# Attention and feed-forward on one core: a projection moved into the second feed-forward group, and the steps of the norms in another order

## The diff under test

The projection of the last pair but one (`end.step(-1)`) no longer runs ahead of group 0 but in group 1, between its first gate and up product and the down projection of group 0; it writes the two PSUM banks called `late` (4 and 5) in place of `side` (5 and 6). Its `norm_o` moves from the last pair to the end of VectorE's group 0, its `add_y` to group 1. TensorE waits for that addition in group 1, not in group 0. In the last pair the second norms of groups 0 and 1 are made at other steps of the sums: the rstd of group 0 goes ahead of `add_x` of group 1, its apply from step 12 to 9, the statistics of group 1 from step 10 to 11. In the groups the first norm of group g+2 (statistics on VectorE, rstd on GpSimd) goes ahead of the second norm of group g+1, and `add_x1` of group g-1 goes ahead of `second_apply` of group g+1.

```diff
 # GpSimd, last pair
                         if last and done == 7:
                             add_x(g0)
                         if last and done == 8:
+                            rstd_of(g0, 1, False)
+                        if last and done == 9:
                             add_x(g1)
-                        if last and done == 10:
-                            rstd_of(g0, 1, False)
 # GpSimd, group
             def group(g, has):
+                if has(2):
+                    rstd_of(g.step(2), 0, True)
                 if has(1) and g.number != 0:
                     rstd_of(g.step(1), 1, False)
                 if has(2):
-                    rstd_of(g.step(2), 0, True)
                     add_x(g.step(2))
 # TensorE, group
                 if has(0):
                     gate_up(g, 0)
+                if g.number == 1:
+                    pe.wait_ge(h_ready, g.times(HB))
+                    project_o(end.step(-1), late)
...
                 if g.number == 0:
                     pe.wait_ge(o_kept, 2 * PAIRS)
+                if g.number == 1:
                     pe.wait_ge(y_added, LAST)
...
             turn(Pair(pe, 0, 0))
-            project_o(end.step(-1), side)
             over_groups(pe, group)
 # VectorE, last pair
                         if done == 7:
                             second_stats(g0)
+                        if done == 9:
+                            second_apply(g0)
                         if done == 10:
                             invert(q)
+                        if done == 11:
                             second_stats(g1)
-                        if done == 12:
-                            second_apply(g0)
-                        if done == 13:
-                            norm_o(q)
 # VectorE, group
+                if has(2) and g.number != 4:
+                    first_norm(g.step(2))
                 if has(1) and g.number != 0:
                     second_stats(g.step(1))
-                if has(2) and g.number != 4:
-                    first_norm(g.step(2))
                 if has(0):
                     hidden(g, 0)
-                if g.number == 0:
-                    add_y(end.step(-1), side)
+                if g.number == 1:
+                    add_y(end.step(-1), late)
                 if g.number == 4:
                     add_y(end, late)
                     dve.wait_ge(y_added, PAIRS)
                     first_norm(g.step(2))
+                if has(-1):
+                    add_x1(g.step(-1))
                 if has(1):
                     second_apply(g.step(1))
-                if has(-1):
-                    add_x1(g.step(-1))
                 if has(-1):
                     third_stats(g.step(-1))
                 if has(0):
                     hidden(g, 1)
                 if has(0):
                     hidden(g, 2)
+                if g.number == 0:
+                    norm_o(end.step(-1))
```

## The program it belongs to

```python
q, k, v = split_heads(x @ w_q), split_heads(x @ w_k), split_heads(x @ w_v)
attn = softmax(einsum('bnqd,bnkd->bnqk', q, k) * 64 ** -0.5)
o = einsum('bnqk,bnkd->bnqd', attn, v)                    # heads joined: 1024 columns
y = o @ w_proj + b_proj + x
y = (y - mean(y)) * rsqrt(var(y) + 1e-6) * ln_gamma + ln_beta   # first norm
x = layernorm(x + y)                                      # second norm, eps 1e-5
h = silu(x @ wg.T) * (x @ wu.T)                           # int weights / 127
x = layernorm(x + h @ wd.T)                               # third norm, eps 1e-5
```

## Baseline

| | before |
|---|---|
| time, median of 3 runs | 1388.55 us (1384.79 to 1388.83) |
| profiled execution, its time | 1387.39 us |
| profiled execution, span | 1385.5 us |
| busy, TensorE / VectorE / ScalarE / GpSimd | 1322.4 / 1030.1 / 816.1 / 1200.8 us |
| share of the span | 95% / 74% / 59% / 87% |
| mean granted TensorE clock | 0.985 |

### Profiler output for the unedited kernel

The page is one execution under the profiler, slowest core; times in us unless marked ns, Lnnn a source line. Parts: engine busy times, 40 slices in busy tenths (PEclk is TensorE's granted clock), DMA queues, the critical chain, the costliest instruction groups (busy, mean ns, idle before and its releaser), DMA issues.

```text
span 1385.5 us, 23701 instructions
## 1 busy us (share of the span) xinstructions
PE 1322.4 (95%) x9481; PEld 574.9 (41%) x9481; DVE 1030.1 (74%) x1048; ACT 816.1 (59%) x911; POOL 1200.8 (87%) x566
## 2 busy tenths in 40 slices
PE   3799999999999999999999999999999999998786
PEld 2234434444444443444444444344444444432454
DVE  5767777777787777777778777777777877776774
ACT  3355566665566556666556655666655665556344
POOL 6299999999999999999999999999999999999563
PEclk9799999999999999999999999999999999999899
DMA  4000000000000000010000000010000000000011
GB/s 150 7 9 24 24 24 24 14 28 24 24 24 24 25 24 24 24 32 10 24 24 24 24 25 24 24 40 17 10 25 24 24 24 24 19 19 17 2 39 38
DMA packets 44013, 35.79 MB, mean 26 GB/s; under 512 B 21377, under 2 KB 38913, under 8 KB 43905
## 3 DMA queue, kind: packets, MB, share of 16 engines
q1 hardware_dynamic: 42096, 31.93, 8.2%
q10 hardware_dynamic: 1808, 2.36, 0.5%
HBM read 23.33 MB, written 2.36 MB: 19 GB/s over the span
## 4 chain that ended last, share of the span: by engine, by line
PE 79%; DVE 9%; POOL 6%; ACT 4%; issue 1%; DMA 1%; POOLq 0%; ACTq 0%; DVEq 0%; SPq 0%
PE ps L817 30%; PE ps L797 23%; PE ps L802 8%; PE ps L777 7%; PE ps L730 6%; POOL prob_sum L468 4%; DVE q_lo L986 3%; DVE y_tok L1033 3%; ACT q_hi L546 2%; PE ps L828 2%; DVE tile_max L997 1%; POOL rstd L490 1%; PE ps L920 1%; PE ps L929 1%; ACT x_split L656 1%
## 5 line engine op out<-in xcount | busy, mean ns | idle before, releaser
L468 POOL TENSOR_TENSOR prob_sum<-prob_sum,probs 128x1024 f32<-128x1024 f32 (+1 forms) x384 | 971.0, 2529 | 55.0 <-POOL prob_sum L468 0.5
L997 DVE TENSOR_REDUCE tile_max<-ps 128x2 f32<-128x1024 f32 x512 | 589.0, 1215 | 197.0 <-PE ps L777 193.3
L581 ACT ACTIVATE probs<-ps 128x1024 f32<-128x1024 f32 x512 | 523.5, 1024 | 52.8 <-PE ps L802 23.3
L817 PE MATMUL ps<-probs,v_slot 128*64 128x512 f32 x2048 | 455.2, 595 | 0.0
L817 PEld LDWEIGHTS ps<-probs,v_slot 128*64 128x64 f32 x2048 | 153.9, 137 | 263.0 <-issue 244.0
L777 PE MATMUL ps<-k_hi,q_hi 64*128 64x512 f16 x1024 | 197.1, 382 | 12.1 <-DVE tile_max L997 11.8
L468 POOL TENSOR_TENSOR prob_sum<-probs 128x1024 f32<-128x1024 f32 (+1 forms) x64 | 148.8, 2326 | 65.7 <-ACT probs L581 65.7
L588 ACT ACTIVATE o_raw<-ps 128x512 f32<-128x512 f32 x64 | 38.2, 598 | 280.1 <-PE ps L817 280.1
L797 PE MATMUL ps<-q_hi,k_hi 64*128 64x512 f16 x1024 | 194.8, 377 | 4.4 <-DVE y_tok L1033 1.3
L797 PE MATMUL ps<-q_hi,k_lo 64*128 64x512 f16 x1024 | 194.2, 376 | 0.0
L797 PE MATMUL ps<-q_lo,k_hi 64*128 64x512 f16 x1024 | 194.2, 376 | 0.0
(11 more groups left out here) (93 smaller groups left out, 948.8 us busy)
## 6 DMA issues: line engine op xcount, KB each, us to landing
row_inv<-inv_dram SPq DMA_DIRECT2D x64, 256.0 KB, 3.7
w_slot<-w_split SPq DMA_DIRECT2D x31, 192.0 KB, 2.2
x_tok<-in_L_attn_x_dram SPq DMA_DIRECT2D x4, 512.0 KB, 13.3
x_slot<-x_split SPq DMA_DIRECT2D x4, 512.0 KB, 3.0
wp_slot<-in_L_attn_w_proj_dram SPq DMA_DIRECT2D x32, 64.0 KB, 2.0
out_dram<-x_split SPq DMA_DIRECT2D x8, 256.0 KB, 2.3
m_tile<-max_rows SPq DMA_DIRECT2D x64, 2.0 KB
sum_t<-row_sum SPq DMA_DIRECT2D x64, 4.0 KB, 2.0
```

The costliest lines, as they stand in the source:

```text
L468: pool.tensor_tensor(tot, a, probs[:, kt, heads, :], ALU.add).then_inc(summed, 1)
L581: act.activation(probs[:, step % KT, :, :], ring_of(f"S{step}").rearrange("p (h n) -> p h n", h=2), ACT.Exp).then_inc(exped, 1)
L817: mm = pe.matmul(o_ps[ROWS[h], :], v_slot[p.parity][:, kt, ROWS[h]], probs[:, kt, h, :], start=kt == 0, stop=kt == KT - 1)
L997: dve.tensor_reduce(tile_max[:, m // 2::KT, m % 2], couple_of(m).rearrange("p (h n) -> p h n", h=2), AX_X, ALU.max).then_inc(row_max, 1)
```

## Measured

About level: a run takes 0.49% more time than it did.

The changed kernel took 1394.55 us (median of 7 runs, 1391.98 to 1396.59); the kernel before, run beside it, 1386.47 us (7 runs, 1384.79 to 1390.23). The ratio is 1.0049, 95% interval 1.0035 to 1.0064: slower by about 7 us. The profiled execution of the changed kernel took 1394.11 us, with a span of 1392.2 us.

A forecast was written before the change was run, and what follows sets the result against it. In the last 108 us no engine was taken as full; a chain through all of them sets the end. Gains of 3 + 3, about 6 us off 1388.55, gave likeliest 1382.5 us, range 1376.5 to 1389.

The forecast's parts named there:

- TensorE is free for group 0's gate and up some 8 us sooner: Before group 0: with the projection taken out of this place, gate and up can begin at about 1282 us, some 8 us sooner.
- Of these 8 us 2 to 4 are kept: Groups 0 and 1: GpSimd's rstd ends at 1287.32 us, norm and projection (6.06 us) return before the down projection; 2 to 4 us gained.
- In the later groups the new order hides waits: Later groups: first-norm statistics and rstd run during the second norm's input addition; a tenth of mean_var and shift waits, 3 us, goes.
- The strongest way to the other side: Second norm's apply waits behind the residual addition, about 1 us in each of six groups; about 1393 us; slower given 0.09.

## Review

### Why the prediction was wrong

**The outcome.** The change made the kernel 7 to 8 us slower (1394.55 against 1386.47 us), where about 6 us less were forecast (1382.5 us). It is the sum of two parts of opposite sign. The projection moved into group 1, with the new steps of the last pair, alone gave 1381.17 us against 1387.86 us for the kernel before; the new order of the norms in the groups alone gave 1402.55 us against 1388.09 us.

**The main cause** is that VectorE's apply of the second norm (minus the mean, times the rstd) now runs beside GpSimd's `add_x` (times gamma, plus the residual, two instructions) in groups 2 to 6 and is held up by it. In the old order GpSimd made the second norm's rstd, then the next group's first-norm rstd, and only then, after ScalarE's share, `add_x`; VectorE's apply fell into the time of the small rstd. In the new order the second norm's rstd comes last, so the apply that it releases and `add_x` run at the same time (in three of the five groups they start 0.55 us apart). The apply's four pieces take about 0.34 us each alone, and in group 5 the two that met the two instructions of `add_x` (1.26 us each) took 1.37 and 1.42 us; five applies took 14.60 us in place of 5.52 us, and the transposition, and with it the next gate and up product, waits for them (in group 5 TensorE waited 4.58 us for the apply, where it had waited 1.56 us). In the kernel before only group 1's apply had met `add_x` (3.04 us), and the moved projection ended that meeting (1.11 us). With one added wait that starts `add_x` only when the apply is done, and all else as in the changed kernel, the applies took 1.1 us again and the kernel 1383.14 us, 11.4 us less. From group 1's transposition to group 7's, the changed kernel is 11.03 us longer than the same kernel with the old order of the norms (79.17 and 68.14 us); the wait alone took back 8.96 us of these. The rest of the 11.4 us lies ahead of group 0's transposition, where the wait does nothing: 2.57 us between the two traces, for which the runs show no cause.

The hold-up fits what the Trainium skill says on its page "SBUF — State Buffer", section "Who interferes with whom": VectorE and GpSimd share a pair of SBUF ports, a `tensor_scalar` that runs in a two-port mode takes the pair, and the instruction that comes second is fully blocked until the first is done. The trace agrees in the lengths: the pieces of the apply grew to one `add_x` instruction each (1.37 and 1.42 us beside 1.26 us), while `add_x` took 1.26 us beside the apply and 1.27 us without it. Which mode the apply ran in, no run here shows, nor which of the two came second: by the trace the two held pieces started 0.03 and 0.08 us ahead of the `add_x` instruction that held them.

Step by step:

- *TensorE is free for group 0's gate and up some 8 us sooner.* Right: that product started at 1281.88, where it had started at 1289.47.
- *Of these 8 us 2 to 4 are kept, since group 1's input hangs on GpSimd's rstd all the same and the norm and the projection, 6.06 us, come back in group 1.* Right in direction, too small in size. Group 1 did not hang on the rstd: that was done at 1287.32 us, but group 1's apply started only at 1293.94 us, behind group 0's first `hidden` (1292.21 us), which waited for the delayed gate and up product, and the addition of the projection (1292.81 us), and then ran 3.04 us beside `add_x`. With the projection moved it started at 1288.77 us and took 1.11 us, and group 1's transposition followed group 0's by 9.39 us in place of 15.02 us. And the norm and the projection took 1.22 + 2.02 = 3.24 us in the new place: the norm had run beside GpSimd's sums, the projection (1285.89 to 1289.67 us) at a granted clock of 0.50 of full speed. The move alone, with the steps of the last pair, was worth 6 to 7 us.
- *In the later groups the new order hides waits, and a tenth of them, 3 us, leaves the chain.* This is the step that failed, in its sign: the new order alone made the kernel 14.5 us slower (1402.55 against 1388.09 us), with five applies of 16.07 us together in place of 5.52 us. The waits were read as something that the order could only shorten. ScalarE's wait for the shift did fall, from 31.8 to 23.2 us, but GpSimd's wait for the statistics rose from 30.7 to 48.4 us, and the apply met `add_x`. A tenth of a sum of waits is no measured term; the sum had to be made of what the new order places side by side.
- *The strongest way to the other side: the apply behind the addition waits for the down projection, 1393 us.* The time is near, the mechanism isn't the main one: with this order put back alone the kernel took 1392.68 us, 1.9 us less than the changed one. VectorE's new order as a whole, with that of the statistics, does cost more once the overlap is gone: with GpSimd's old order it still made the kernel 4.6 us slower (1385.8 against 1381.17 us). How much of that is the wait for the down projection, no run shows.

Left open: what makes up the remaining 4 us by which the new order alone was slower than its longer applies explain (14.5 us, of which 10.55 us are the applies). One candidate is TensorE's clock: from group 1's transposition to group 7's it was busy 62.33 us at a granted clock of 0.90, where the kernel before took 57.48 us for the same work at 0.95; no run separates this from the rest. That the rstd of the second norm comes later, behind the first's, cost nothing where it was tried: with the projection moved and VectorE's new order, the kernel with the late rstd and the added wait took 1383.14 us, the one with the early rstd 1385.8 us.

### What to carry to other kernels

When a change reorders work on one engine, lay out what each released instruction will then run beside, not only what it waits for: a VectorE instruction of 0.34 us that met a GpSimd instruction of 1.26 us took 1.4 us, on the critical path, and such meetings came five groups in a row. An extra wait that keeps two such instructions apart can be faster than the overlap (1383.14 against 1394.55 us). And a change of several parts is priced part by part: here one part was worth 6 to 7 us and the other cost more than twice that.

### What the runs showed of the hardware

- The hold-up works instruction by instruction: of the four pieces of an apply two ran at 343 and 346 ns, and only the two that met `add_x` took 1374 and 1420 ns. In the last pair of the changed kernel, where GpSimd's sums and `add_x` of group 1 ran without a pause beside it, the apply of group 0 took 5.11 us, each of its four pieces 1297 to 1428 ns.
- `o_norm` (VectorE, two inputs from SBUF, 128x1024) took 2.28 us beside GpSimd's sums and 1.22 us where GpSimd was idle. GpSimd was held up in its turn: its addition of 128x4 numbers, 0.20 us at the median, took 1.18 us in the kernel before when it started during `o_norm` (at 1284.72 us), and it ended 0.06 us after `o_norm`.
- The 16 matmuls of the projection took 3.78 us at a granted clock of 0.50 (the lower level, 1.2 GHz), TensorE having waited 3.21 us for `o_norm` just before, and 2.02 us at 1.00 (2.4 GHz) in the new place.
